# Laying out the diagonals of the eigenvalue problem inside the block that finds the eigenvalues

### What does this kernel compute?

```python
def _L0_gnn_ref(x, adj, Wg0, bg0, Wg1, bg1, Wih, Whh, bih, bhh):
    h = relu(einsum('ts,bsh->bth', adj, x @ Wg0 + bg0))
    h = relu(einsum('ts,bsh->bth', adj, h @ Wg1 + bg1))
    for p in range(1, 5):                  # LSTMs over windows of 1 to 4 nodes
        nw = Tv // p
        wins = h[:, :nw * p, :].reshape(Bv * nw, p, Hd)
        last = _lstm_last(Wih[p - 1], Whh[p - 1], bih[p - 1], bhh[p - 1], wins)
        h = h.at[:, arange(nw) * p + (p - 1), :].set(last.reshape(Bv, nw, Hd))
    return h

def _L1_gnn_ref(features, A, W1, b1, W2, b2):
    L_norm = ...                           # normalized Laplacian of adj, 128 x 128
    _, U = jnp.linalg.eigh(L_norm)
    agg = einsum('mn,bnd->bmd', U.T, features)
    return einsum('nm,bmd->bnd', U, relu(agg @ W1 + b1) @ W2 + b2)

x = x + _L0_gnn_ref(_layernorm(x), adj, ...)
x = x + _L0_ffn_ref(_layernorm(x), ...)    # 8 experts, the best 2 of each row
x = x + _L1_gnn_ref(_layernorm(x), adj, ...)
x = x + _L1_ffn_ref(_layernorm(x), ...)    # an LSTM over 128 steps
```

### What does the change do?

The instructions that lay out the diagonals (`setup`, `setup_products`, `setup_sums`) are no longer a block of their own. They run at the head of the next block, which holds the eigenvalue passes and the window LSTMs, and each of the 69 on DVE counts 0.35 in the pacing; `whole` grows by 24. PE computes the products, then the first three gates of LSTM length 1, then the column sums. For this the buffers of the tridiagonalization lie inside two arrays of the eigenvalue passes: those that are still read (`full`, `gath`, `minusA`, `Q_`, `products1`, `products2`) in the later segments of `P`, the others in `coef`.

```diff
-    reduce_stack, sb = stack()
-    full, gath = sb("full", [N, N]), sb("gath", [N, N])
+    def carved(whole):
...
+    kept_sb = carved(P[:, 1:BSEG, :, :].rearrange("p g j m -> p (g j m)"))
+    sb = carved(coef[:].rearrange("p k a l s -> p (k a l s)"))
+    full, gath = kept_sb("full", [N, N]), kept_sb("gath", [N, N])
...
-    with nc.Block() as block:
-        @block.tensor
-        def _(pe):
-            T.matmul(bank[2][:, 0:N], minusA[:], Q_[:], start=True, stop=True).then_inc(pe1, 1)
-            T.transpose(bank[3][:, 0:N], Q_[:], ident).then_inc(pe1, 1)
-            pe.wait_ge(dve1, 2)
-            T.matmul(bank[0][:, 0:N], ones[:], products1[:], start=True, stop=True)
-            T.matmul(bank[1][:, 0:N - 1], ones[:], products2[:, 0:N - 1], start=True, stop=True).then_inc(pe1, 1)
...
+    def setup_products(pe):
+        T.matmul(bank[1][:, 0:N], minusA[:], Q_[:], start=True, stop=True)
+        T.transpose(bank[1][:, N:2 * N], Q_[:], ident).then_inc(pe1, 1)
+
+    def setup_sums(pe):
+        pe.wait_ge(dve1, 2)
+        T.matmul(bank[5][:, 0:N], ones[:], products1[:], start=True, stop=True)
+        T.matmul(bank[5][:, N:2 * N - 1], ones[:], products2[:, 0:N - 1], start=True, stop=True).then_inc(pe1, 1)
+
+    def setup(v, tick):
+        chain = Chain(v, dve1)
+        def c(instruction):
+            chain(instruction)
+            tick(0.35)
+        v.wait_ge(pe1, 1)
...
-        whole = PASSES * (HALF * ROW + (44 + 2 * BSEG + 2 * (BSEG - 2)) * OTHER) + 14.0
+        whole = PASSES * (HALF * ROW + (44 + 2 * BSEG + 2 * (BSEG - 2)) * OTHER) + 38.0
...
+        setup(v, tick)
         for i in range(PASSES):
...
     @block.tensor
     def _(pe):
+        setup_products(pe)
         for p, batches, count, turns in plan:
...
                             mm.then_inc(sm["gates"], 1)
+                        if (p, i, s, j) == (1, 0, 0, 0):
+                            setup_sums(pe)
                     if (p, i, s) == (2, 1, 0):
                         locate(pe)
```

More of the change, by code:

```diff
@@ L5 @@
 from contextlib import ExitStack
+import math
 import numpy as np
@@ L149, in eigen, with take @@
     P = vsb("P", [N, BSEG, SEGLEN + 2, M])
-    reduce_stack, sb = stack()
-    full, gath = sb("full", [N, N]), sb("gath", [N, N])
+    def carved(whole):
+        taken = [0]
+        def take(name, shape):
+            n = math.prod(shape[1:])
+            part = whole[:, taken[0]:taken[0] + n]
+            taken[0] += n
+            return part if len(shape) == 2 else part.rearrange("p (a b) -> p a b", a=shape[1])
+        return take
+    kept_sb = carved(P[:, 1:BSEG, :, :].rearrange("p g j m -> p (g j m)"))
+    sb = carved(coef[:].rearrange("p k a l s -> p (k a l s)"))
+    full, gath = kept_sb("full", [N, N]), kept_sb("gath", [N, N])
     A = sb("A", [N, 2 * N])
@@ L158, in eigen @@
     sc = sb("sc", [N, 16])
-    minusA, Q_, least = sb("minusA", [N, N]), sb("Q_", [N, N]), sb("least", [N, N])
+    minusA, Q_, least = kept_sb("minusA", [N, N]), kept_sb("Q_", [N, N]), sb("least", [N, N])
     with nc.Block() as block:
@@ L218, in eigen @@
     REST, NORM, SIGN, NZ, SN, QX, RV, YC, UNIT, SQ, INV, V0, GE, RY, YN, VZ, NV = *range(16), 17
-    xs, products1, products2 = sb("xs", [N, 2, N]), sb("products1", [N, N]), sb("products2", [N, N])
+    xs, products1, products2 = sb("xs", [N, 2, N]), kept_sb("products1", [N, N]), kept_sb("products2", [N, N])
     head = lambda t: xs[:, t % 2, 0:1]
@@ L425, in eigen, with forward, backward @@
-    reduce_stack.close()
+    def setup_products(pe):
[11 more added lines that the diff above has]
+        v.wait_ge(pe1, 1)
+        c(V.tensor_tensor(products1[:], Q_[:], bank[1][:, 0:N], ALU.mult))
+        c(V.tensor_tensor(products2[:, 0:N - 1], Q_[:, 0:N - 1], bank[1][:, 1:N], ALU.mult))
+        c(V.tensor_copy(QT[:], bank[1][:, N:2 * N]))
+        v.wait_ge(pe1, 2)
+        c(V.tensor_scalar(drow[:], bank[5][:, 0:N], -SCALE, None, ALU.mult))
+        c(V.tensor_scalar(E[:, 0:N - 1], bank[5][:, N:2 * N - 1], -1.0, None, ALU.mult))
+        c(V.memset(eabs[:], 0.0))
+        c(V.memset(e2[:], 0.0))
+        c(V.memset(elp[:], 0.0))
+        c(V.memset(bis_d[:], PAD))
+        c(V.memset(bis_e[:], 0.0))
+        c(V.tensor_scalar(el[:, 0:N], E[:], SCALE, None, ALU.mult))
+        c(absolute(eabs[:, 1:N + 1], el[:, 0:N]))
+        c(V.tensor_copy(dl[:, 0:N], drow[:]))
+        for lv in range(1, LEVELS):
+            size, blocks = SIZES[lv], N // SIZES[lv]
+            at = slice(OFF[lv], OFF[lv] + size)
+            own = tb(f"own{lv}").unsqueeze(2).to_broadcast([N, blocks, size])
+            c(V.tensor_tensor(full[:], eabs[:, 1:N + 1], tb(f"before{lv}"), ALU.mult))
+            c(V.tensor_tensor(gath[:], eabs[:, 0:N], tb(f"after{lv}"), ALU.mult))
+            c(V.tensor_tensor(full[:], full[:], gath[:], ALU.add))
+            c(V.tensor_tensor(full[:], drow[:], full[:], ALU.subtract))
+            c(V.tensor_tensor(gath[:].rearrange("p (b s) -> p b s", s=size),
+                              full[:].rearrange("p (b s) -> p b s", s=size), own, ALU.mult))
+            c(V.tensor_reduce(dl[:, at], gath[:].rearrange("p (b s) -> p s b", s=size), ROW_AXIS, ALU.add))
+            c(V.tensor_tensor(full[:], el[:, 0:N], tb(f"before{lv}"), ALU.mult))
+            c(V.tensor_tensor(full[:], el[:, 0:N], full[:], ALU.subtract))
+            c(V.tensor_tensor(gath[:].rearrange("p (b s) -> p b s", s=size),
+                              full[:].rearrange("p (b s) -> p b s", s=size), own, ALU.mult))
+            c(V.tensor_reduce(el[:, at], gath[:].rearrange("p (b s) -> p s b", s=size), ROW_AXIS, ALU.add))
+        for lv in range(LEVELS):
+            c(V.tensor_copy(elp[:, OFF[lv] + 1:OFF[lv] + SIZES[lv]], el[:, OFF[lv]:OFF[lv] + SIZES[lv] - 1]))
+        c(V.tensor_tensor(e2[:, 0:ALL], el[:], el[:], ALU.mult))
+        def forward(dst_d, dst_e, lane, at, lv, n):
+            o = OFF[lv]
+            c(V.tensor_copy(dst_d[:, at:at + n, lane], dl[:, o:o + n]))
+            if n > 1:
+                c(V.tensor_copy(dst_e[:, at + 1:at + n, lane], e2[:, o:o + n - 1]))
+        def backward(dst_d, dst_e, lane, at, lv, n):
+            o, size = OFF[lv], SIZES[lv]
+            c(V.tensor_copy(dst_d[:, at:at + n, lane], dl[:, o + size - n:o + size][:, ::-1]))
+            c(V.tensor_copy(dst_e[:, at:at + n, lane], e2[:, o + size - n:o + size][:, ::-1]))
+        forward(bis_d, bis_e, 0, 0, 0, HALF)
+        backward(bis_d, bis_e, 1, 0, 0, HALF)
+        forward(bis_d, bis_e, 2, 0, 1, SIZES[1])
+        forward(bis_d, bis_e, 3, 0, 2, SIZES[2])
+        forward(bis_d, bis_e, 3, SIZES[2], 3, SIZES[3])
+        c(absolute(full[:], drow[:]))
+        c(V.tensor_tensor(full[:], full[:], eabs[:, 0:N], ALU.add))
+        c(V.tensor_tensor(full[:], full[:], eabs[:, 1:N + 1], ALU.add))
+        c(V.tensor_reduce(width[:, 0:1], full[:], ROW_AXIS, ALU.max))
+        c(V.tensor_scalar(width[:, 0:1], width[:, 0:1], 1.00001, 1e-6, ALU.mult, ALU.add))
+        c(V.tensor_scalar(lo[:], tb("share"), width[:, 0:1], None, ALU.mult))
+        c(V.tensor_scalar(left[:], ones[:, 0:LEVELS], width[:, 0:1], -1.0, ALU.mult, ALU.mult))
+        c(V.tensor_scalar(width[:], tb("first"), width[:, 0:1], None, ALU.mult))
+        c(V.tensor_scalar(coef[:, :, 0, :, :], bis_e[:].unsqueeze(3).to_broadcast([N, HALF, LANES, SHIFTS]),
+                          -1.0, None, ALU.mult))
+        c(V.memset(P[:, 0, 0, :], 0.0))
+        c(V.memset(P[:, 0, 1, :], 1.0))
@@ L565, in eigen @@
                 block, lambda name, shape, dt=F32: beside.enter_context(nc.sbuf_tensor(name, shape, dt)),
-                locate, located_read)
+                locate, located_read, setup_products, setup_sums)
             @block.vector
@@ L1266, in early_layers, with window_lstms @@
     return Early(products, evictions, scalars)
-def window_lstms(nc, ctx, bank, block, sb, H, wih, whh, bias, locate, located_read):
+def window_lstms(nc, ctx, bank, block, sb, H, wih, whh, bias, locate, located_read, setup_products, setup_sums):
     V, S, T = nc.vector, nc.scalar, nc.tensor
@@ L1979, in first_graph_layers, with windows @@
                                 (small_loaded, len(small) * 16))
-        def windows(block, sb, locate, located_read):
-            return window_lstms(nc, ctx, bank, block, sb, H, p["Wih"], p["Whh"], winbias, locate, located_read)
+        def windows(block, sb, *beside):
+            return window_lstms(nc, ctx, bank, block, sb, H, p["Wih"], p["Whh"], winbias, *beside)
         x_kept, taken3, taken4 = sem("x_kept"), sem("taken3"), sem("taken4")
```

### What did one profiled run look like?

How to read it: one execution, slowest core, us unless ns; L and a number is a source line. 1 busy time by engine, 2 the same in 40 slices (tenths; PEclk the granted TensorE clock), 3 DMA queues, 4 the chain that set the end, 5 groups by cost and what they waited for, 6 DMA issues and landing times. The chain is left out here.

```text
span 1954.1 us, 28232 instructions
## 1 busy us (share of the span) xinstructions
PE 1706.0 (87%) x7007; PEld 1019.5 (52%) x7007; DVE 1317.8 (67%) x5422; ACT 938.0 (48%) x2523; POOL 318.4 (16%) x732
## 2 busy tenths in 40 slices
PE   7999999937666888999569999999997958999997
PEld 3445666613222444222366777777765744555554
DVE  6777676688888798875768898880274593444443
ACT  3884676627333333333125666666665732333322
POOL 1222222200000000000012333333332010000000
PEclk9999898978778898999659999999998977999999
DMA  6000000000000000000100000000000000000000
GB/s 178 1 1 1 1 2 1 2 0 1 0 1 0 1 1 1 0 1 0 43 1 1 0 0 0 0 0 0 0 1 1 1 0 1 12 12 20 11 11 21
DMA packets 14558, 16.04 MB, mean 8 GB/s; under 512 B 1780, under 2 KB 11768, under 8 KB 13816
## 3 DMA queue, kind: packets, MB, share of 16 engines
q1 hardware_dynamic: 14456, 14.95, 2.8%
HBM read 10.75 MB, written 4.19 MB: 8 GB/s over the span
## 5 line engine op out<-in xcount | busy, mean ns | idle before, releaser
L1320 PE MATMUL psum<-wide,Wih 128*128 128x512 f32 (+1 forms) x504 | 325.7, 764 | 118.1 <-DVE win_o L1374 60.1
L1593 PEld LDWEIGHTS psum<-Whh,hT 128*128 128x128 f32 x2048 | 248.4, 192 | 61.7 <-issue 55.7
L1593 PE MATMUL psum<-Whh,hT 128*128 128x128 f32 x2048 | 249.3, 275 | 0.0
L1576 PE MATMUL psum<-wide,Wih 128*128 (+1 forms) x516 | 242.7, 593 | 1.0 <-PEq L1500 1.0
L1320 PEld LDWEIGHTS psum<-wide,Wih 128*128 128x128 f32 x504 | 105.3, 213 | 248.8 <-issue 103.3
L1624 ACT ACTIVATE scaled<-psum,weight 128x128 f32<-128x128 f32 x512 | 145.9, 369 | 125.5 <-PE psum L1593 125.5
L1645 POOL TENSOR_TENSOR total<-total,scaled 128x512 f32<-128x512 f32 x112 | 142.9, 1276 | 245.0 <-ACT scaled L1624 245.0
L232 PE MATMUL psum<-tab 128*128 128x512 f32 x320 | 175.7, 635 | 0.0
L1610 ACT ACTIVATE hT<-psum,b 128x512 f32<-128x512 f32 x258 | 167.6, 695 | 6.9 <-PE psum L1576 5.7
L1323 PE MATMUL psum<-win_o,Whh 128*128 128x512 f32 (+1 forms) x288 | 139.3, 566 | 0.0
L1772 PEld LDWEIGHTS psum<-lstm_state,lstm_V 128*128 128x128 f32 x768 | 99.4, 196 | 68.7 <-DVE lstm_state L1844 55.3
(11 more groups left out here) (545 smaller groups left out, 3058.0 us busy)
## 6 DMA issues: line engine op xcount, KB each, us to landing
out<-x SPq DMA_DIRECT2D x16, 256.0 KB, 3.4
tab<-in_tables SPq DMA_DIRECT2D x1, 1378.5 KB, 6.1
Wih<-in_Wih SPq DMA_DIRECT2D x1, 1024.0 KB, 5.5
Whh<-in_Whh SPq DMA_DIRECT2D x1, 1024.0 KB, 9.1
Wih<-in_W SPq DMA_DIRECT2D x1, 1024.0 KB, 6.1
Whh<-in_W SPq DMA_DIRECT2D x1, 1024.0 KB, 8.2
L_gnn_Wg<-in_L_gnn_Wg SPq DMA_DIRECT2D x2, 64.0 KB, 5.1
L_gnn_W<-in_L_gnn_W SPq DMA_DIRECT2D x2, 64.0 KB, 3.1
```

Of the source, the lines that this page charges most:

```text
L1320: mm = T.matmul(bank[4 * j + gate][:, 0:cols], wih[:, w], at(p, batches, count, i * 2 + j, s), start=True, stop=s == 0)
L1576: T.matmul(bank[2 * (n % 2) + c][:, :], prm["W1"][:, e * HIDDEN + c * N:e * HIDDEN + (c + 1) * N], xnT[:, bass.ds(g, 1), :].rearrange("p a ...
L1593: mm = T.matmul(bank[4 + e % 2][:, at], hT[e % 2][c][:, at], prm["W2"][:, w:w + DIM], start=c == 0, stop=c == 1)
```

### How fast was the old version?

| | |
|---|---|
| median of 3 runs | 1950.89 us (1948.46 to 1956.57) |
| profiled execution | 1955.95 us, span 1954.1 us |
| busy PE / DVE / ACT / POOL | 1706.0 (87%) / 1317.8 (67%) / 938.0 (48%) / 318.4 us (16%) |
| block that lays out the diagonals | about 397 to 421 us |
| eigenvalue passes, five of about 97 us | 421.5 to about 904 us |
| end of the block with the window LSTMs | about 936 us |

### What happened to the run time?

Run time went down by 0.52%.

The changed kernel takes 1945.49 us (median of 20 runs, 1942.55 to 1960.28), the kernel before, timed beside it, 1956.62 us (20 runs, 1948.46 to 1971.99). The ratio is 0.9948, 95% interval 0.993 to 0.9965. The profiled executions have spans of 1942.8 and 1954.1 us.

A forecast was written before the change was run, and what follows sets the result against it. DVE was taken as the tighter engine first, PE in the last pass, the end set by the start of LSTM length 4. Savings 8 + 6 + 1 less 2 and 6 gave 7 us off 1950.89: 1943 us, range 1925 to 1957.

The forecast's parts named there:

- The end is set by when the LSTM of length 4 can start: Eigenvalue and LSTM block: length 4 fills PE; its start comes after about 7 fewer eigenvalue units, 8 us saved.
- The length of that last LSTM doesn't change: End of the block: the LSTM of length 4 fills PE, and its length stays the same.
- The slower pace shortens DVE's waits by 6 us: Before LSTM length 4: slower pacing shortens DVE's forget-gate waits, 35.3 us in all, by say 6 us.
- the block boundary: Between the layout of the diagonals and the eigenvalue passes: 1 us saved.
- The column sums queue behind three gate matmuls, 2 us: Layout of the diagonals: column sums now wait behind three gate matmuls, a loss of 2 us.
- LSTM steps stay barred until the first pass ends: Steps past (2,1,0) come due some 16 units early; PE idles, DVE meets a backlog, perhaps 6 us lost.
- The sum in the block: Whole change: 8 + 6 + 1 - 2 - 6 = 7 us saved of 1950.89.

### Why was the prediction right in its number and wrong in its cause?

The forecast was 1943 us: 7 us saved of 1950.89, all of it in the block that holds the eigenvalue passes and the window LSTMs (1950.89 less 7 is 1943.9). Measured were 1945.49 us against 1956.62, a ratio of 0.9948 and 11.1 us saved. That the two totals are so near is luck twice over: the kernel before takes 5.7 us more in 20 runs than in the three that the forecast started from, and the gain lies elsewhere.

The main cause of the gain is TensorE's clock behind the block, in code that the change does not touch. The block takes 539.5 and 539.4 us in two profiles of the changed kernel and 540.3 and 538.6 us in two of the kernel before: no gain. Behind it the changed kernel takes 1006.4 us in both profiles, the kernel before 1017.1 and 1015.6 us, because TensorE is granted its full clock in places where before it had half: the last group of router matmuls takes 4 us at 0.93 of full clock against 7 us at 0.50, and the layer of the last LSTM 369.1 against 376.7 us. Copies of no use showed that this hangs on when the later work starts and needs nothing of the change: with nine of them at the end of its block the kernel before took 1007.8 us behind it, and with four the changed kernel took 1015.6 us.

- **The end is set by when the LSTM of length 4 can start; before that point DVE has some 7 units (microseconds as the pacing counts them) less of eigenvalue work, 8 us saved: this held.** Up to the first gates of length 4, the block less DVE's waits took 344.2 instead of 352.0 us, 7.8 us less. The work did not vanish: it is done beside LSTM length 4, where DVE is busy for 115 of 159 us. With the first barred steps allowed one turn later, the start came 8.6 us earlier still and the block ended 8.6 us earlier.
- **The length of that last LSTM doesn't change: nearly.** From there to the block's end it took 159.0 instead of 157.2 us, and PE's waits for DVE in that stretch grew from 4.2 to 6.9 us.
- **The slower pace shortens DVE's waits by 6 us: right in size, wrong in place, and outweighed.** The forecast put this on the forget gate. Ahead of length 4 it was the wait for `win_g`, at the first position of each window, that fell, from 11.0 to 4.8 us; the wait for the forget gate rose there from 11.6 to 21.8 us. With the block boundary a wait of 0.5 us went, where 1 us was forecast.
- **The column sums queue behind three gate matmuls, 2 us: right in kind.** DVE waited 2.1 us for them instead of 0.6.
- **LSTM steps stay barred until the first pass ends; PE idles and DVE meets a backlog, 6 us: right in kind, too small.** PE stood 28.8 us ahead of the sum for which the steps are barred, and DVE then 6.97 us for the forget gate. With only this bar moved one turn later, the block took 530.9 us, 8.6 us less. The forecast had the barred steps come due some 16 units ahead of the end of the pass. By the constants in the kernel the first of them came due 2 units ahead of it (73.7 and 75.7 of 291 units), where in the kernel before it came due 16 units after it (67.6 and 51.6 of 267). So DVE met one overdue step, its gates and its state. Another 3.6 us of the forget gate's rise ahead of length 4 stayed with the later bar (15.2 against 11.6 us); what makes them is open.
- **The sum in the block.** 7.8 us less work ahead of length 4, 5.2 us more waits there and 1.8 us more behind it leave 0.8 us between the two first profiles, where 7 were forecast. DVE's own work in the whole block is 468.6 to 468.8 us wherever the layout of the diagonals runs, so that a new order can give at most DVE's waits, some 71 us. The overlap does give something once nothing stands in its way: with the later bar the block takes 530.9 us against 540.3 and 538.6.
- **Left out: the clock behind the block.** The prediction put at nothing what lies there. The traces show that alignment decides: where the clock fell to half for 37.5 us 10.6 to 10.7 us after the block's end, the part behind it took 1006.4 to 1007.8 us (four kernels), and where it fell after 9.5 to 9.8 us, 1015.6 to 1017.2 us (the other four). The Trainium skill, TensorE: Matmul & The Clock Gate, part 1, says that the clock gate's activity window is free-running and doesn't reset when the kernel starts, so that the moment of a change depends on where in the window the first matmul lands. The traces agree that the same work meets the clock's steps in different places, but they also show that the alignment isn't drawn anew in each profiled execution: the kernel before, profiled twice, had that fall 9.7 and 9.6 us after the block, the changed one 10.6 us both times, though the time ahead of the block differed by 5.1 us between the first two.

What stays open: what ties the end of the block to the clock's steps, and how often executions that were only timed have which pattern. The tie is there inside the block already: its last stretch at half clock (apart from one that starts within 1 us of its end) begins 68.8, 68.9 and 68.8 us before its end in three profiles with the layout of the diagonals outside, and 71.3, 71.3 and 71.4 us in three with it inside and no copies. In the first three the clock first fell 3.9, 2.1 and 4.5 us after the start of the block, and the block took 540.3, 538.6 and 540.9 us: its length took up the difference. In executions that were only timed the parts can't be told apart, so that the 10 us behind the block are shown for the profiled ones alone. The kernel before spreads over 20 us and more, and its time follows its mean granted clock (1947 us at 0.920, 1955 us at 0.915, 1966 us at 0.909). Part of such a spread lies ahead of the block, which began 389 to 408 us into the eight profiled executions.

### What carries over to other kernels?

Where one engine has work through most of a stretch, count its work and its waits: a new order of the same work can give at most that engine's waits, and work of its own that fills another engine's idle time saves only what it takes off those waits. When work is added to a schedule by estimated time, look for a bar in it that was placed for the old schedule: here the first barred step was due 16 units after the pass and then 2 units before its end, and moving the bar took 8.6 us off the profiled block, more than the change itself gave there. And compare the changed stretch and the untouched rest separately: a gain that lies in code nobody touched may come from the clock's alignment, and a few useless microseconds inserted ahead of it tell.

### What did the hardware show that was not expected?

The same 32 small matmuls of the router take 4 or 7 us, and the whole part behind the block 1006 or 1016 us, 1%, when copies of 1.0 or 2.2 us are put ahead of it. In one case work added to DVE (nine copies, 2.2 us) made the profiled part behind it 9.3 us shorter (1007.8 against 1017.1 us). DVE's own time in a block of over 1,200 instructions, gaps included, repeated within 0.2 us in six profiles on different clocks (468.6 to 468.8 us): all variation of the block was in its waits. And the end of the block met the clock's steps alike in executions whose time ahead of it differed: 9.6 to 9.8 us from the end to the fall of the clock with 391.6, 396.7 and 404.5 us until the block.
